# The last stage of a convolution block with mixed experts: scale and shift channel by channel, sums in both halves of PSUM

## The edit

Scale and shift are applied together, one channel at a time over several pieces: VectorE does so for pieces 0 to 3, 6 to 10 and 11 to 15 with 32 operations each, and ScalarE for pieces 4 and 5. GpSimd and the bf16 terms of the shift are gone. TensorE sums x and mixture alone, in the two halves of PSUM by turns, and takes the x of the first two pieces ahead of the norm's last steps. All 16 pieces of x have a place of their own in SBUF, so that no load waits for a store. The diff, with declarations and set-up left out:

```diff
@@ -125,23 +125,23 @@
 PIECES = 16
 PIECE_TILES = ALL_TILES // PIECES
 PIECE = PIECE_TILES * OWN
-R_SLOTS, RING_SLOTS, LATE_SLOTS = 5, 4, 5
+R_SLOTS, RING_SLOTS, LATE_SLOTS = 5, 4, 6
 EARLY = R_SLOTS + LATE_SLOTS
-OWN_AT = [FLUSH_FROM + 2 * FLUSHES + 6 * i for i in range(EARLY)]
-X_PLACES = R_SLOTS + RING_SLOTS + LATE_SLOTS
-PE_PIECES = [1, 3, 5, 7, 9, 11, 14]
-POOL_SCALES = PE_PIECES[5:]
-OTHER_PIECES = [i for i in range(PIECES) if i not in PE_PIECES]
-FIRST_HALF = PIECE_TILES // 2
-OTHER_PARTS = [(0, 0, FIRST_HALF), (0, FIRST_HALF, PIECE_TILES)] + [(i, 0, PIECE_TILES) for i in OTHER_PIECES[1:]]
-OUT_ORDER = [0, 1, 2, 3, 4, 5, 6, 7, 8, 10, 9, 12, 11, 13, 15, 14]
+OWN_FROM, OWN_TO = FLUSH_FROM + 2 * FLUSHES, UNITS - CV_SLOTS - 1
+OWN_AT = [OWN_FROM + (OWN_TO - OWN_FROM) * i // (EARLY - 1) for i in range(EARLY)]
+assert R_SLOTS + LATE_SLOTS + RING_SLOTS + 1 == PIECES
+PE_PIECES = [1, 3, 5, 7, 9, 11, 13]
+X_AFTER = {1: [2], 2: [3, 4], 4: [5, 6]}
+DVE_PIECES = [i for i in range(PIECES) if i not in PE_PIECES]
+DVE_SCALES = [(0, 4), (6, 11), (11, PIECES)]
+ACT_SCALES = (4, 6)
+OUT_ORDER = [0, 1, 2, 3, 4, 6, 5, 8, 7, 10, 9, 12, 11, 14, 13, 15]
 BANK_TILES = [13, 12, 12, 12]
-TERM_AT = 32
 
 TAPS_SIZE = 2 * BLOCK_CH * POS
 X_SIZE = X_SLOTS * 2 * COLS
 KEPT_SIZE = (FIRST_OF[2] - FIRST_OF[1]) * KEPT
-PROD_SIZE = TILES * (EXPERT_COLS + D)
+PROD_SIZE = max(TILES * (EXPERT_COLS + D), PIECE)
 MIXED = ALL_TILES * OWN
 LATE_AT = PROD_SIZE + MIXED
 KEPT_AT = TAPS_SIZE + X_SIZE + PLACE // 2
...
@@ -207,10 +207,11 @@
 
         def x_res(i):
 
-            slot = i % X_PLACES
-            where, at = (resid, slot) if slot < R_SLOTS else (ring, slot - EARLY)
-            if R_SLOTS <= slot < EARLY:
-                where, at = arena[:, LATE_AT:ARENA], slot - R_SLOTS
+            where, at = (resid, i) if i < R_SLOTS else (ring, i - EARLY)
+            if R_SLOTS <= i < EARLY:
+                where, at = arena[:, LATE_AT:ARENA], i - R_SLOTS
+            if i == PIECES - 1:
+                where, at = arena, 0
             return where[:, at * PIECE:(at + 1) * PIECE].rearrange("p (t o) -> p t o", o=OWN)
 
         tap_rows = ring[:, 0:C]
...
@@ -266,8 +263,10 @@
         var2, root2, inv2, tmp2 = (sb(f"{n}2", [P, OWN]) for n in ("var_eps", "root", "inverse", "newton"))
 
         psum = [ctx.enter_context(nc.psum_tensor(f"psum{i}", [P, 4 * BANK], fp32)) for i in range(2)]
-        scaled_piece = psum[1][:, 0:PIECE].rearrange("p (t o) -> p t o", o=OWN)
-        scale_again = psum[1][:, 4 * BANK - OWN:]
+
+        def scales_before(i):
+
+            return 1 + [first <= i < end for first, end in DVE_SCALES].index(True)
 
         def unit_psum(u):
             return psum[u % 2][:, 0:TILES_OF[u] * TILE_AT].rearrange("p (t c) -> p t c", c=TILE_AT)
...
@@ -445,25 +443,17 @@
 
 
             sp.wait_ge(unit_done, UNITS)
-            for i in range(EARLY, X_PLACES):
+            for i in range(EARLY, EARLY + RING_SLOTS):
                 load_own(i)
+            sp.wait_ge(aggregated, PAIRS + 1)
+            load_own(PIECES - 1)
             for i in OUT_ORDER:
                 if i in PE_PIECES:
-                    first = i * PIECE
-                    if i == PE_PIECES[-1]:
-                        first += (BANK_TILES[0] + BANK_TILES[1]) * OWN
-                        sp.wait_ge(evacuated_half, len(PE_PIECES))
-                        sp.dma_start(out[:, i * PIECE:first], mixed[:, i * PIECE:first]).then_inc(out_stored, 16)
                     sp.wait_ge(out_ready_pe, PE_PIECES.index(i) + 1)
-                    sp.dma_start(out[:, first:(i + 1) * PIECE], mixed[:, first:(i + 1) * PIECE]).then_inc(out_stored, 16)
-                for n, (j, first, end) in enumerate(OTHER_PARTS):
-                    if i == j:
-                        part = slice(i * PIECE + first * OWN, i * PIECE + end * OWN)
-                        sp.wait_ge(out_ready, n + 1)
-                        sp.dma_start(out[:, part], mixed[:, part]).then_inc(out_stored, 16)
-                if i + X_PLACES < PIECES:
-                    load_own(i + X_PLACES)
-            sp.wait_ge(out_stored, 16 * (len(PE_PIECES) + 1 + len(OTHER_PARTS)))
+                else:
+                    sp.wait_ge(out_ready, DVE_PIECES.index(i) + 1)
+                sp.dma_start(out[:, i * PIECE:(i + 1) * PIECE], mixed[:, i * PIECE:(i + 1) * PIECE]).then_inc(out_stored, 16)
+            sp.wait_ge(out_stored, 16 * PIECES)
 
         @block.tensor
         def _(pe):
...
@@ -550,39 +540,57 @@
                 done.then_inc(unit_done, 1)
 
 
+            def banks_of(k, banks):
+
+                first = 0
+                for bank, n in enumerate(BANK_TILES):
+                    if bank in banks:
+                        yield psum[k % 2][:, bank * BANK:bank * BANK + n * OWN], first, n, bank
+                    first += n
+
+            def take_x(k, banks):
+
+                i = PE_PIECES[k]
+                for there, first, n, bank in banks_of(k, banks):
+                    if k >= 2 and bank == 0:
+                        pe.wait_ge(evacuated_half, k - 1)
+                    if k >= 2 and bank == 2:
+                        pe.wait_ge(out_ready_pe, k - 1)
+                    nc.tensor.matmul(there, ident[:, :], x_res(i)[:, first:first + n].rearrange("p t o -> p (t o)"),
+                                     start=True, stop=False)
+
+            def take_mixture(k):
+
+                for there, first, n, bank in banks_of(k, range(4)):
+                    at = PE_PIECES[k] * PIECE_TILES + first
+                    done = nc.tensor.matmul(there, ident[:, :], mixed[:, at * OWN:(at + n) * OWN], start=False, stop=True)
+                    if bank % 2:
+                        done.then_inc(pe_summed, 1)
+
+
+            pe.wait_ge(ident_ready, 1)
+            pe.wait_ge(gated, UNITS)
+            pe.wait_ge(x_res_in[PE_PIECES[0]], 16)
+            take_x(0, range(4))
+            pe.wait_ge(x_res_in[PE_PIECES[1]], 16)
+            take_x(1, (2, 3))
             pe.wait_ge(aggregated, PAIRS + 1)
             nc.tensor.matmul(psum[1][:, BANK:BANK + OWN], all_mean[:, :], mv2[:, :, 0], start=True, stop=True).then_inc(averages, 1)
             pe.wait_ge(centred, 2)
             nc.tensor.matmul(psum[1][:, 0:OWN], all_mean[:, :], spread2[:, :], start=True, stop=True).then_inc(averages, 1)
-
-
-            pe.wait_ge(ident_ready, 1)
+            pe.wait_ge(var_ready, 2)
+            take_x(1, (0, 1))
+
+
             for k, i in enumerate(PE_PIECES):
-                pe.wait_ge(x_res_in[i % X_PLACES], 16 * (i // X_PLACES + 1))
-                first = 0
-                for bank, n in enumerate(BANK_TILES):
-                    if k >= 1 and bank == 0:
-                        pe.wait_ge(evacuated_half, k)
-                    if k >= 1 and bank == 2:
-                        pe.wait_ge(out_ready_pe, k)
-                    nc.tensor.matmul(psum[0][:, bank * BANK:bank * BANK + n * OWN], ident[:, :],
-                                     x_res(i)[:, first:first + n].rearrange("p t o -> p (t o)"), start=True, stop=False)
-                    first += n
-                if i in POOL_SCALES:
-                    pe.wait_ge(scaled_pool, POOL_SCALES.index(i) + 1)
+                if ACT_SCALES[0] <= i < ACT_SCALES[1]:
+                    pe.wait_ge(scaled_act, 1)
                 else:
-                    pe.wait_ge(scaled, k + 1)
-                pe.wait_ge(shift_ready, 1)
-                first = 0
-                for bank, n in enumerate(BANK_TILES):
-                    there = psum[0][:, bank * BANK:bank * BANK + n * OWN]
-                    at = i * PIECE_TILES + first
-                    nc.tensor.matmul(there, ident[:, :], mixed[:, at * OWN:(at + n) * OWN], start=False, stop=False)
-                    done = nc.tensor.matmul(there, term_ones[:, :], shift_terms[:, 0:n, :].rearrange("p t o -> p (t o)"),
-                                            start=False, stop=True)
-                    first += n
-                    if bank % 2:
-                        done.then_inc(pe_summed, 1)
+                    pe.wait_ge(scaled, scales_before(i))
+                take_mixture(k)
+                for later in X_AFTER.get(k, ()):
+                    pe.wait_ge(x_res_in[PE_PIECES[later]], 16)
+                    take_x(later, range(4))
 
         @block.gpsimd
         def _(pool):
...
@@ -616,23 +624,6 @@
                     load_corner(pool, p + X_SLOTS, corner_in)
                     load_corner_ends(pool, p + X_SLOTS, corner_in)
 
-
-            pool.wait_ge(split_done, 1)
-            def shift(i, first, end):
-
-                pool.wait_ge(x_res_in[i % X_PLACES], 16 * (i // X_PLACES + 1))
-                own = x_res(i)[:, first:end]
-                nc.gpsimd.tensor_tensor(own, own, aff2[:, 1, :].unsqueeze(1).broadcast_to([P, end - first, OWN]),
-                                        ALU.add).then_inc(shifted, 1)
-
-            for part in OTHER_PARTS:
-                shift(*part)
```

(80 more changed lines are left out.)

## What the kernel has to compute

```python
residual = x                                     # 32 x 256 x 56 x 56, float32
y = relu(batchnorm1(depthwise_conv3x3(x)))
q = einsum('nchw,dc->ndhw', y, proj_w) + proj_b
dist2 = squared_distance(q, prototypes)          # 4 prototypes
weights = softmax(-abs(gamma) * dist2)
expert_out = einsum('nchw,eoc->neohw', y, expert_w)
mixed = einsum('neohw,nehw->nohw', expert_out, weights)
out = relu(batchnorm2(mixed) + residual)         # the last stage
```

## Where the time went without the edit

| what | value |
| --- | --- |
| time, median of 3 runs | 1243.87 us (1242.68 to 1304.48) |
| profiled execution, timed by the span of its slowest core | 1244.0 us |
| spans of the 8 cores | 1223.0 to 1244.0 us |
| TensorE, VectorE, ScalarE, GpSimd busy | 82%, 80%, 69%, 41% of the span |
| VectorE: last unit's mixture done, norm's scale and shift done | 1180.8 us, 1190.7 us |
| last store issued | 1237.94 us |

### One profiled run, no edit

How to read it: one execution, slowest core, us unless ns; L and a number is a source line. 1 busy time by engine, 2 the same in 40 slices (tenths; PEclk the granted TensorE clock), 3 DMA queues, 4 the chain that set the end, 5 groups by cost and what they waited for, 6 DMA issues and landing times.

```text
span 1244.0 us, 17843 instructions; the slowest of 8 cores (1223.0 to 1244.0 us)
## 1 busy us (share of the span) xinstructions
PE 1016.3 (82%) x6404; PEld 751.3 (60%) x6404; DVE 997.8 (80%) x2055; ACT 852.7 (69%) x757; POOL 511.8 (41%) x655
## 2 busy tenths in 40 slices
PE   7756666767766766677659999999999999999777
PEld 4322233333323323233249999999999999999744
DVE  8777787878788787777757677888888888889996
ACT  6777788888888888788755455655556666555435
POOL 8766778878778787777700000000000000000065
PEclk9888898899899899888879999999999999999979
DMA  8999999999999999999976798896666666666467
GB/s 243 327 285 309 311 321 325 334 331 334 332 333 339 326 342 332 328 324 324 306 243 191 233 281 279 278 288 242 220 219 223 228 229 229 224 214 222 138 237 290
DMA packets 114175, 345.56 MB, mean 278 GB/s; under 512 B 39192, under 2 KB 58936, under 8 KB 105896
## 3 DMA queue, kind: packets, MB, share of 16 engines
q1 hardware_dynamic: 97848, 338.65, 80.3%
q0 software_dynamic: 16128, 5.70, 2.7%
q10 hardware_dynamic: 112, 0.07, 0.0%
HBM read 228.56 MB, written 115.61 MB: 277 GB/s over the span
## 4 chain that ended last, share of the span: by engine, by line
PE 48%; DMA 37%; ACT 7%; DVE 4%; issue 2%; SPq 1%; POOL 1%; DVEq 0%; ACTq 0%
PE psum L548 36%; DMA taps_x_kept_then_mixture<-in_x 27%; PE psum L516 9%; ACT taps_x_kept_then_mixture L642 5%; DMA conv_scratch<-n_conv_then_y_then_x_own 4%; DMA n_conv_then_y_then_x_own<-conv_scratch 3%; PE psum L568 1%; DMA taps_x_kept_then_mixture<-in_x_last_col 1%; PE psum L580 1%; ACT n_conv_then_y_then_x_own L666 1%; DMA taps_x_kept_then_mixture<-conv_scratch 1%; DMA n_conv_then_y_then_x_own<-conv_of_last_columns 1%; DVE taps_x_kept_then_mixture L881 1%; ACT n_conv_then_y_then_x_own L685 1%; SPq L346 0%
## 5 line engine op out<-in xcount | busy, mean ns | idle before, releaser
L516 PE MATMUL psum<-taps_x_kept_then_mixture 128*64 128x392 f32 x2048 | 417.2, 555 | 190.0 <-ACT taps_x_kept_then_mixture L642 154.4
L548 PE MATMUL psum<-xperts_projection_linear,n_conv_then_y_then_x_own 128*128 128x196 f32 x3072 | 513.5, 330 | 4.5 <-ACT n_conv_then_y_then_x_own L685 4.3
L548 PEld LDWEIGHTS psum<-xperts_projection_linear,n_conv_then_y_then_x_own 128*128 128x128 f32 x3072 | 510.8, 190 | 7.1 <-ACT n_conv_then_y_then_x_own L685 6.9
L516 PEld LDWEIGHTS psum<-taps_x_kept_then_mixture 128*64 128x64 f32 x2048 | 179.6, 152 | 388.3 <-issue 378.7
L642 ACT ACTIVATE taps_x_kept_then_mixture<-taps_x_kept_then_mixture 16x2688 f32<-16x2688 f32 x128 | 312.4, 2441 | 103.2 <-DMA taps_x_kept_then_mixture<-in_x 102.9
L767 DVE COPY taps_x_kept_then_mixture<-taps_x_kept_then_mixture 32x2688 f32<-32x2688 f32 x128 | 203.0, 1587 | 121.7 <-DMA taps_x_kept_then_mixture<-in_x 120.6
L807 DVE BATCH_NORM_STATS2 ept_and_stats_then_x_own<-n_conv_then_y_then_x_own 128x6 f32<-128x392 f32 x512 | 252.4, 556 | 4.5 <-ACT n_conv_then_y_then_x_own L666 0.6
L625 POOL TENSOR_TENSOR ept_and_stats_then_x_own<-ept_and_stats_then_x_own,affine 128x1568 f32<-128x1568 f32 (+2 forms) x5 | 14.1, 2840 | 559.6 <-DVE shift_rest L908 559.6
L333 POOL DMA_DIRECT2D taps_x_kept_then_mixture<-in_x x252 | 237.4, 947 | 2.0 <-DVE taps_x_kept_then_mixture L776 1.7
L685 ACT ACTIVATE n_conv_then_y_then_x_own<-n_conv_then_y_then_x_own,affine 128x1024 f32<-128x1024 f32 x192 | 226.7, 1227 | 7.9 <-DMA n_conv_then_y_then_x_own<-conv_scratch 7.3
L666 ACT ACTIVATE n_conv_then_y_then_x_own<-psum 128x1568 f32<-128x1568 f32 x128 | 186.6, 1458 | 15.8 <-DMA conv_scratch<-n_conv_then_y_then_x_own 8.2
(11 more groups left out here) (123 smaller groups left out, 488.3 us busy)
## 6 DMA issues: line engine op xcount, KB each, us to landing
taps_x_kept_then_mixture<-in_x SPq DMA_DIRECT2D x128, 784.0 KB, 13.1
conv_scratch<-n_conv_then_y_then_x_own SPq DMA_DIRECT2D x128, 672.0 KB, 12.2
n_conv_then_y_then_x_own<-conv_scratch SPq DMA_DIRECT2D x82, 1024.0 KB, 7.1
n_conv_then_y_then_x_own<-conv_of_last_columns SPq DMA_DIRECT2D x14, 1024.0 KB, 5.3
out<-taps_x_kept_then_mixture SPq DMA_DIRECT2D x14, 784.0 KB, 4.4
conv_of_last_columns<-taps_x_kept_then_mixture SPq DMA_DIRECT2D x10, 896.0 KB, 10.5
ept_and_stats_then_x_own<-in_x_own SPq DMA_DIRECT2D x7, 784.0 KB, 8.7
taps_x_kept_then_mixture<-in_x POOLq DMA_DIRECT2D x252, 18.0 KB, 6.4
```

Of the source, the lines that this page charges most:

```text
L516: done = nc.tensor.matmul(psum[p % 2][h * POS:(h + 1) * POS, j * BANK:j * BANK + SUB], taps_at[:, block % 2, 2 * (p % BLOCK_PAIRS) + h, :] ...
L548: done = nc.tensor.matmul(unit_psum(u)[:, t, 0:COLUMNS], y_of(u)[:, g, t * P:(t + 1) * P], weights[:, g, :], start=g == 0, stop=g == G - 1)
```

## Timing with the edit

Change in run time: +1.5%.

The change made the kernel slower: 1261.09 us (median of 5 runs, 1259.14 to 1263.03) against 1244.12 us before (median of 5), a ratio of 1.0149 with a 95% interval of 1.0127 to 1.0172. In some executions the cores of one die show a lower granted clock and a time some per cent longer; such runs are in the medians of this document, and its ratios leave them out.

A forecast was written before the change was run, and what follows sets the result against it. TensorE was to bound the last stage: first scaling to 1196.7, 31.7 us of sums to 1228.4, 2 us of waits, evacuation and relu to 1232.7, a 7 us store to 1240; leaning to this, it predicted 1241 us, range 1235 to 1251.

The forecast's parts named there:

- The price of an operation: VectorE's strided scale and shift in the last stage: about 0.19 us for 196 elements, at a contiguous copy's rate.
- The first scaling: VectorE's 32 strided operations over four pieces after the norm, before any sum: from 1190.7 to 1196.7 us.
- The upper price: VectorE's strided operations at the rate of the statistics: 0.27 and 0.32 us each.
- dear case: VectorE's operations in the last stage at the statistics' rate, 0.27 and 0.32 us each, with 29.5 us of scaling.
- The strongest way to the other side: Last stage: VectorE's scaling and additions end at 1236, late additions hold up ScalarE's relus, and the kernel takes 1247 us.
- the other way: Last stage with TensorE as the path: sums end at 1228.4 us, the last store brings the end to 1240.
- The additions: VectorE's part of the last stage: nine additions of 1.75 us each.
- The scaling term: VectorE's scaling in the last stage at the rate of the statistics: 29.5 us.
- 2 us of waits: TensorE's waits for ScalarE in the last stage: about 2 us, from 1228.4 to 1230.4.
- TensorE's own terms: TensorE after the first scaling: seven mixtures and five x pieces, 12 x 2.64 = 31.7 us.
- The last store: End of the span: storing a whole piece, estimated at 7 us, from 1232.7 to 1240.
- the time stayed within 2%: Whole kernel: a time within 2% of 1244 us, given a chance of 0.94.

## Looking back

### Why the prediction was wrong

**The main cause.** The last stage grew from 51.2 to 72.1 us because an operation that scales and shifts one channel's floats, 32 apart, takes VectorE more than twice the forecast time. VectorE does its scaling and adding in one row, 45.9 + 15.7 = 61.6 us, and the end waits for all of it but the last two additions. Before, it scaled as many pieces and summed as many in 41.7 us. Two runs show that this row sets the end: with the first scaling split into two shorter ones, VectorE's work rose by 4.7 us and the stage by 4.2, although the first sum came 4.5 us earlier; with the same number of operations of the same sizes on contiguous floats, the scaling fell from 45.9 to 29.8 us and the stage to 59.6.

**The price of an operation was the step that failed.** I forecast 1241 us, and for it an operation of 0.19 us, from the rate of a contiguous copy plus a fixed part of 0.07 us. Measured were 0.43 us for 196 elements and 0.50 for 245. The first scaling was to take 6.0 us for four pieces, 1.5 us a piece, less than the 1.78 us that the kernel before took to scale a piece of neighbouring floats; it took 13.73. Two things were missing. Single floats 32 apart cost 16.1 of the 45.9 us: contiguous operations of the same number and size took 29.8, and pairs of floats at the same step 30.6. And the two scalars that each operation reads from SBUF cost 11.2 us: with constants in their place the scalings took 34.7. These two were measured one at a time; what an operation without either would cost was not tried.

**The upper price was no bound.** The prediction's dear case, 0.27 and 0.32 us an operation, came from the strided statistics, 96 elements in 0.17 us. They read neighbouring floats in pairs, and have no scalars from SBUF. So they show neither cost. The copy shows neither of them either. That 0.17 us is 0.07 us plus 1.04 ns an element doesn't follow from their one row, as it has one size only. Taken from them, 29.5 us of scaling came out. Contiguous operations cost 29.8 us in the end, but they pay for their scalars, so the two agree by chance.

**The strongest way to the other side had the right mechanism and the wrong size.** It said that VectorE's scalings and nine additions hold up ScalarE's relus, with the work done at 1236 and the kernel at 1247 us; the forecast leaned to the other way, with TensorE as the path. The additions held: 15.7 us. The scaling term was 29.5 us and measured 45.9. That is 16.4 us too little, more than the 14 us between 1247 and 1261. The range to 1251 us was therefore too narrow on that side, and the forecast, a few microseconds faster, had the wrong sign.

**The path was put on TensorE, with 2 us of waits.** No row stood behind these 2 us. TensorE's own terms held by themselves: an x or a mixture of one piece took 2.65 us at the full clock, against 2.64 forecast. But the first mixture came 13.8 us after the norm's end, where 6 were forecast, and TensorE idled for another 8.93 us in the middle. The second half of PSUM did not keep it busy, as piece 9's x waits for piece 5, which ScalarE evacuates after the relu of piece 6, which waits for a whole scaling of five pieces on VectorE. Piece 7's mixture waits for the same scaling in any case; 4.3 of the 8.93 us lie behind its end. With all operations contiguous that stretch still lasted 4.35 us; with piece 5 evacuated first it went, and the stage fell only from 58.1 to 56.8 us, because on seven of the eight cores VectorE's third scaling was next.

**What the change would have needed.** The change gave VectorE no more pieces. Before, it scaled 14 of the 16 as well, one piece at a time, with the scales of all channels in one operation of 1568 neighbouring floats, about 25 us in all; the shift was with GpSimd and TensorE. Now the shift is in the same operation, and the 14 pieces take 45.9 us. Even on contiguous floats, where an operation scales elements of all channels by one channel's numbers, 96 of them take 29.8 us, and in the better order the stage takes 56.8 us and not 51.2. Of these 5.6 us VectorE's longer row is about 4 (45.5 against 41.7 us); the rest was not taken apart.

**What held.** The last store took 6.4 us from its relu's end to the end of the span, against 7 forecast for a whole piece; and the time stayed within 2%, which had a chance of 0.94. That is no sign that the working was right: the last stage is some 4% of the span, so that it could grow by 41% and the kernel by 1.5%.

### What to carry to other kernels

Price a strided operation from a row that has the same access, single words or pairs, and the same operands; a contiguous copy gave less than half of what these operations cost, a statistic over pairs about two thirds. When per-channel scalars force one operation per channel, the channel should be the contiguous direction, or have two neighbours at each stop, which this layout of 32 channels side by side does not give; here one operation a piece over all channels, with the scales repeated, took about 25 us for 14 pieces, without the shift, against 29.8 us for contiguous operations. And add up the engine's whole row before and after, from measured rows: 41.7 us became 61.6, and with that neither the second half of PSUM nor an earlier first sum could help.

### What the runs showed of the hardware

**Single words and pairs.** VectorE's scale and shift of 245 floats cost 0.50 us with every float 32 from the last, 0.33 us with pairs of neighbours 32 apart, and 0.32 us contiguous. The Trainium skill, in "Vector Engine (DVE) Microarchitecture Reference", section 5.2 "Measured stream behaviour on trn2", says that a port keeps its full rate only where its words come in runs of at least two neighbours on an 8-byte boundary, and that between such runs any hop is free; the runs here agree, with 30.6 us for pairs and 29.8 us for contiguous floats in the three scalings.

**The fixed part.** With three sizes, 98, 196 and 245 elements, about 0.145 us of each strided operation did not depend on its size, and constants in place of two scalars from SBUF took 0.12 us off. The Trainium skill, in "VectorE: DVE Perf Modes", section "The TRN2 errata — SBUF-src ops pay a fixed extra latency per instruction", advises operations of at least 512 elements so that a cost that comes between instructions is paid less often; these had 196 and 245, and splitting 196 into twice 98 raised that scaling from 13.7 to 18.4 us, which agrees with the advice. The reason is another matter: with constants 196 elements took 0.303 us and 245 took 0.391, close to in proportion, so nearly all of the fixed part seen here went with the scalars.

**ScalarE.** 98 elements with two scalars from SBUF cost 0.36 us contiguous and 0.46 us at the step of 32 floats. The strided scaling of two pieces took 14.6 us, and held back the first relu and piece 4's sum (VectorE waited 1.67 us for it) when VectorE's own operations were contiguous.
